# Inverse standard deviations of two layer norms by a GpSimd power instead of a ScalarE guess with VectorE corrections

## What was changed

Before, the inverse standard deviation is found in three parts: VectorE computes half of (variance + 1e-5); ScalarE takes its bits as an integer and gets a first guess by an exponential; VectorE applies two Newton corrections (six instructions for the batch of 16 in the first norm, four for each sequence in the second). After, GpSimd adds 1e-5 to the variance and raises the sum to the power -0.5, two instructions in each place. In the first norm they stand behind the builds of the first two key blocks; in the loop they stand at the start of GpSimd's round b, for sequence b-3. ScalarE's guesses and VectorE's corrections are gone; the waits go to the new semaphores.

```diff
@@ gpsimd
             for b in range(2):
                 build_keys(pool, b, b)
+            pool.wait_ge(mv1_done, B)
+            pool.tensor_scalar(safe_var1[:, :], mv1[:, :, 1], EPS, None, ALU.add).then_inc(safe1_done, 1)
+            pool.wait_ge(safe1_done, 1)
+            pool.wait_ge(cols_ready, 2)
+            pool.tensor_tensor(rstd1[:, :], safe_var1[:, :], power[:, :].broadcast_to([P, B]), ALU.pow).then_inc(rstd1_done, 1)
+
             pool.wait_ge(obias_done, 1)
...
+            def inverse_std(b):
+                pool.wait_ge(mv2_done, b + 1)
+                pool.tensor_scalar(safe_var2[:, :], mv2[:, 1:2], EPS, None, ALU.add).then_inc(safe2_done, 1)
+                pool.wait_ge(safe2_done, b + 1)
+                pool.tensor_tensor(rstd2[:, :], safe_var2[:, :], power[:, :], ALU.pow).then_inc(rstd2_done, 1)
+
             def keys_ahead(b):
+                if 0 <= b - 3 < B:
+                    inverse_std(b - 3)
                 for g in range(1, G):
@@ scalar
             for g in range(G):
-                if g == 2:
-
-                    act.wait_ge(rstd1_step, 1)
-                    act.activation(guess1[:, :], half_var1[:, :].bitcast(I32), ACT.Exp, scale=GUESS_SCALE,
-                                   bias=guess_bias[:, :]).then_inc(guess1_done, 1)
-
                 act.wait_ge(k_mm, g + 1)
...
-            def guess_inverse_std(b):
-
-                act.wait_ge(hv2_done, b + 1)
-                act.activation(guess2[:, :], half_var2[:, :].bitcast(I32), ACT.Exp, scale=GUESS_SCALE,
-                               bias=guess_bias[:, :]).then_inc(guess2_done, 1)
-
...
-                if 0 <= b - 2 < B:
-                    guess_inverse_std(b - 2)
@@ vector
             dve.wait_ge(mv1_done, B)
-            dve.tensor_scalar(half_var1[:, :], mv1[:, :, 1], EPS, 0.5, ALU.add, ALU.mult).then_inc(rstd1_step, 1)
-            dve.wait_ge(rstd1_step, 1)
-
-            dve.wait_ge(guess1_done, 1)
-            for n, (y, better) in enumerate(((guess1, rstd1), (rstd1, rstd1))):
-                dve.tensor_tensor(newton1[:, :], y[:, :], half_var1[:, :], ALU.mult).then_inc(rstd1_step, 1)
-                dve.wait_ge(rstd1_step, 3 * n + 2)
-                dve.tensor_tensor(newton1[:, :], newton1[:, :], y[:, :], ALU.mult).then_inc(rstd1_step, 1)
-                dve.wait_ge(rstd1_step, 3 * n + 3)
-                dve.scalar_tensor_tensor(better[:, :], newton1[:, :], 1.5, y[:, :], ALU.subtract, ALU.mult,
-                                         reverse0=True).then_inc(rstd1_step, 1)
-                dve.wait_ge(rstd1_step, 3 * n + 4)
+            dve.wait_ge(rstd1_done, 1)
...
-                dve.wait_ge(mv2_done, b + 1)
-                dve.tensor_scalar(half_var2[:, :], mv2[:, 1:2], EPS, 0.5, ALU.add, ALU.mult).then_inc(hv2_done, 1)
-
-            def newton_step(b, n):
...
-                dve.tensor_scalar(newton2[:, :], y[:, :], y[:, :], half_var2[:, :],
-                                  ALU.mult, ALU.mult).then_inc(rstd2_step, 1)
-                dve.wait_ge(rstd2_step, b * 4 + (2 * n + 1))
-                dve.scalar_tensor_tensor(rstd2[:, :], newton2[:, :], 1.5, y[:, :], ALU.subtract, ALU.mult,
-                                         reverse0=True).then_inc(rstd2_step, 1)
-
             def norm(b, k):
 
-                dve.wait_ge(rstd2_step, b * 4 + 4)
+                dve.wait_ge(rstd2_done, b + 1)
...
                 if 0 <= b - 3 < B:
-                    newton_step(b - 3, 0)
-                    newton_step(b - 3, 1)
                     norm(b - 3, b - 3)
```

More of the change, by code:

```diff
@@ L91, in flamingo_layer @@
     EPS = 1e-5
-    GUESS_SCALE = -0.5 * math.log(2.0) / 2 ** 23
-    GUESS_BIAS = 0.5 * math.log(2.0) * (126 - 0.043)
     ROW = 2 * D + 2
@@ L128, in flamingo_layer @@
         busy_src = sb("busy_src", [P, 512], BF16)
-        zero_col, guess_bias = sb("zero_col", [P, 1]), sb("guess_bias", [P, 1])
+        zero_col, power = sb("zero_col", [P, 1]), sb("power", [P, 1])
         before = sb("before", [P, P], BF16)
@@ L164, in flamingo_layer @@
         mv1 = sb("mv1", [P, B, 2])
-        guess1, half_var1, newton1, rstd1 = (
-            sb(n, [P, B]) for n in ("guess1", "half_var1", "newton1", "rstd1"))
-        guess2, half_var2, newton2 = (sb(n, [P, 1]) for n in ("guess2", "half_var2", "newton2"))
+        safe_var1, rstd1 = sb("safe_var1", [P, B]), sb("rstd1", [P, B])
+        safe_var2 = sb("safe_var2", [P, 1])
         w1_sb = sb("w1_sb", [P, E, F])
@@ L286, in flamingo_layer @@
         v_mm, vtail_mm, v_done, vtail_done = sem("v_mm"), sem("vtail_mm"), sem("v_done"), sem("vtail_done")
-        st1_done, mv1_done, rstd1_step, xn1_done = sem("st1_done"), sem("mv1_done"), sem("rstd1_step"), sem("xn1_done")
-        guess1_done = sem("guess1_done")
+        st1_done, mv1_done, safe1_done, rstd1_done, xn1_done = sem("st1_done"), sem("mv1_done"), sem("safe1_done"), sem("rstd1_done"), sem("xn1_done")
         xt_mm, xt_done = sem("xt_mm"), sem("xt_done")
@@ L298, in flamingo_layer @@
         at_mm, at_done = sem("at_mm"), sem("at_done")
-        wo_mm, x1_done, st2_done, mv2_done, hv2_done, rstd2_step, xn2_done = (
-            sem("wo_mm"), sem("x1_done"), sem("st2_done"), sem("mv2_done"), sem("hv2_done"), sem("rstd2_step"), sem("xn2_done"))
-        guess2_done = sem("guess2_done")
+        wo_mm, x1_done, st2_done, mv2_done, safe2_done, rstd2_done, xn2_done = (
+            sem("wo_mm"), sem("x1_done"), sem("st2_done"), sem("mv2_done"), sem("safe2_done"), sem("rstd2_done"), sem("xn2_done"))
         x2t_mm, x2t_done, lg_mm, lg_done = sem("x2t_mm"), sem("x2t_done"), sem("lg_mm"), sem("lg_done")
@@ L456, in _ @@
             pool.memset(zero_col[:, :], 0.0).then_inc(cols_ready, 1)
-            pool.memset(guess_bias[:, :], GUESS_BIAS).then_inc(cols_ready, 1)
+            pool.memset(power[:, :], -0.5).then_inc(cols_ready, 1)
             pool.memset(rep[:, :], 0.0).then_inc(zeroed, 1)
```

## The program it belongs to

```python
def _layernorm(x, axis=-1, eps=1e-05):
    m = jnp.mean(x, axis=axis, keepdims=True)
    v = jnp.var(x, axis=axis, keepdims=True)
    return (x - m) / jnp.sqrt(v + eps)

x = x + tanh(g_xattn[0]) * xattn(ctx, ctx, _layernorm(x), ...)   # queries from the normed x
x = x + tanh(g_ffn[0]) * ffn(_layernorm(x), ...)                 # top-1 of 8 experts, gelu
```

## Baseline

| What | Value |
|---|---|
| Times of 3 runs | 200.76, 206.25, 205.71 us (median 205.71) |
| The profiled execution | 200.74 us, span 199.0 us, mean granted clock 0.926 |
| TensorE matmul / weight load busy | 175.3 us (88%) / 147.0 us (74%) |
| VectorE busy | 135.2 us (68%), 531 instructions |
| ScalarE busy | 87.6 us (44%) |
| GpSimd busy | 73.2 us (37%), 122 instructions |
| Chain that ended last | TensorE 82%, VectorE 6%, ScalarE 4%, issue 3%, GpSimd 1% |

### One profiled run, no edit

One profiled execution on the slowest core, in us unless ns is written; L12 is line 12 of the kernel. 1 busy time (PEld: TensorE's weight loads), 2 busy tenths in 40 slices (PEclk: granted clock), 3 DMA queues, 4 the chain that ended last, 5 costly groups with the idle time before them and its releaser, 6 DMA issues.

```text
span 199.0 us, 4890 instructions
## 1 busy us (share of the span) xinstructions
PE 175.3 (88%) x1531; PEld 147.0 (74%) x1531; DVE 135.2 (68%) x531; ACT 87.6 (44%) x256; POOL 73.2 (37%) x122
## 2 busy tenths in 40 slices
PE   7779985999999999999999992878998899999930
PEld 3549754888888889788879882753597899999920
DVE  4879937467876887678887878253865776767430
ACT  0446564454444455444355440101466456556420
POOL 7343004732221158422573303000253354554550
PEclk9999999999999999999999997555589999999995
DMA  4889929000000001100020101661023433321000
GB/s 139 213 257 310 193 66 350 12 0 3 0 0 3 2 3 61 46 3 0 30 80 5 53 0 54 172 201 28 21 89 96 138 91 105 93 87 58 25 13 0
DMA packets 13236, 15.44 MB, mean 78 GB/s; under 512 B 2109, under 2 KB 9616, under 8 KB 13212
## 3 DMA queue, kind: packets, MB, share of 16 engines
q1 hardware_dynamic: 11708, 11.96, 21.0%
q0 software_dynamic: 1504, 3.17, 4.5%
HBM read 10.90 MB, written 4.68 MB: 78 GB/s over the span
## 4 chain that ended last, share of the span: by engine, by line
PE 82%; DVE 6%; ACT 4%; issue 3%; POOL 1%; DVEq 1%; ACTq 0%; POOLq 0%
PE ps L938 18%; PE ps_t L1047 10%; PE ps_t L860 10%; PE ps_e L1034 5%; PE ps_t L1034 5%; PE ps_e L844 4%; PE ps_t L871 4%; PE ps L887 4%; PE ps_t L754 2%; PE ps L883 2%; PE ps L891 2%; PE ps L924 2%; PE ps L739 2%; PE ps L793 2%; PE ps_t L770 2%
## 5 line engine op out<-in xcount | busy, mean ns | idle before, releaser
L938 PE MATMUL ps<-v_bd,probs 128*128 128x90 f32 (+2 forms) x320 | 43.2, 283 | 0.4 <-DVE rows L1199 0.4
L387 POOL TENSOR_TENSOR k_bd<-k_t,halfmask 128x512 f32<-128x512 f32 (+1 forms) x32 | 21.9, 708 | 54.6 <-PE ps_t L871 48.8
L938 PEld LDWEIGHTS ps<-v_bd,probs 128*128 128x128 f32 (+1 forms) x320 | 41.1, 203 | 0.8 <-DVE rows L1199 0.7
L675 ACT ACTIVATE probs<-ps_t 128x512 f32<-128x512 f32 (+1 forms) x48 | 23.2, 531 | 20.7 <-PE ps_t L871 20.7
L578 POOL DMA_INDIRECT out_rows<-res,tok x23 | 22.3, 970 | 24.4 <-DVE res L1424 18.7
L537 POOL DMA_INDIRECT row_table<-rows,slot_int x16 | 16.0, 1001 | 33.8 <-DVE slot_int L1286 30.7
L1047 PE MATMUL ps_t<-w_sb,hid 128*128 x184 | 24.8, 278 | 1.0 <-DVE yb L1415 0.9
L1047 PEld LDWEIGHTS ps_t<-w_sb,hid 128*128 128x128 f32 x184 | 22.4, 192 | 1.7 <-issue 1.5
L860 PE MATMUL ps_t<-q_t,k_bd 64*128 64x128 f32 (+1 forms) x320 | 22.1, 280 | 1.4 <-ACT probs L675 1.4
L860 PEld LDWEIGHTS ps_t<-q_t,k_bd 64*128 64x128 f32 (+1 forms) x320 | 18.8, 183 | 2.6 <-ACT probs L675 1.6
L1175 DVE TENSOR_REDUCE shift<-ps_e 128x12 bf16<-128x924 f32 x16 | 17.8, 1111 | 2.6 <-PE ps_e L844 2.6
(11 more groups left out here) (195 smaller groups left out, 299.8 us busy)
## 6 DMA issues: line engine op xcount, KB each, us to landing
ctx_t<-row_table SPq DMA_DIRECT2D x23, 129.0 KB
w_sb<-in_L_ffn_w SPq DMA_DIRECT2D x1, 2048.0 KB, 8.5
w_tile<-in_L_ffn_w SPq DMA_DIRECT2D x5, 256.0 KB, 2.6
row_table<-guard SPq DMA_DIRECT2D x1, 1032.0 KB, 11.4
x_sb<-in_x SPq DMA_DIRECT2D x4, 256.0 KB, 5.3
rows<-in_ctx SPq DMA_DIRECT2D x4, 154.0 KB
b_bc<-in_L_ffn_b SPq DMA_DIRECT2D x1, 512.0 KB, 5.8
out_rows<-res,tok POOLq DMA_INDIRECT x23
```

Of the source, the lines that this page charges most:

```text
L387: last = nc.gpsimd.tensor_tensor(k_bd[:, k % 2, part].rearrange("p (h l) -> p h l", h=HH), src[:, :, keys], mask[:, :, keys], ALU.mult)
L675: act.activation(probs[0:rows_used, b % 2, c0 * P:c1 * P], bank[3 + n][0:rows_used, 0:(c1 - c0) * P], ACT.Exp, scale=SCALE).then_inc(exp_d ...
L938: last = pe.matmul(place, probs[0:m, b % 2, c * P:c * P + P], values.broadcast_to([m, times, h1 - h0, HV]), start=(c == 0), stop=(c == CH ...
```

## On the chip

Slower: a run takes 10.7% more time than it did.

| | before | after |
|---|---|---|
| Median of 10 runs (lowest to highest) | 201.64 us (200.03 to 206.25) | 225.14 us (221.48 to 228.58) |
| Ratio to the kernel before | 1 | 1.1075, 95% interval 1.1000 to 1.1151 |
| Profiled execution, span | 200.74, 199.0 us | 221.03, 219.3 us |
| Mean granted clock | 0.926 | 0.837 |
| VectorE busy | 135.2 us | 117.7 us |

The kernel became 10 to 11.5% slower, although VectorE lost 17.5 us of work. Runs of one kernel lie up to 6 or 7 us apart, the longer ones mostly at a lower granted clock, and the ratio compares the faster runs of each kernel. First the page of the kernel after: its span, the busy times, and the granted clock in 40 slices of 5.5 us (9 is full, 5 is half).

A forecast was written before the change was run, and what follows sets the result against it. TensorE was taken to set the pace at about 5.7 us a sequence; stalls of 7.5 us and small terms summed to about 8 us on 205.7, a little less for stretched before times: 212.5 us, 206.5 to 219 in 8 of 10.

The forecast's parts named there:

- Direction and mechanism: Loop: GpSimd's power queues behind two row scatters after a routing group, so results come late; slower by over 2%, chance 0.83.
- a base 4 us too high: Kernel before: a median of 205.7 us, on which the forecast's added time was put.
- 7.5 + 0.6 + 0.5 and up to 1 us: Three stalls 7.5 us, two following sequences 0.3 each, dearer power 0.5, tail and first norms under 1 either way.
- The three stalls: Behind the first three routing groups, TensorE's shift products wait about 2.5 us each for the shift copy, 7.5 us.
- The pair with its hand-over: GpSimd's add and power after the scatters: 0.26 + 0.26 us, if a power costs no more than an addition.
- the forecast allowed 0.5: GpSimd's power: if dearer than an addition, it may add 0.5 us in all.
- A stall that lowers TensorE's clock: TensorE: stalls that lower its clock would end above the forecast; no size or separate chance given.
- the first norms were put at under 1 us: Tail and first norms: under 1 us either way expected.
- The extra 0.3 us in the round after a group: Sequences after the first and second routing group, with two more scatters in them: about 0.3 us added each.
- No gain from VectorE's shorter work: Ordinary sequences: VectorE loses 1 us of corrections, but that is slack beside TensorE, so nothing is counted.

## Afterwards

### Why the prediction was wrong

**Direction and mechanism were right, the size was not.** The forecast was 212.5 us, 6.8 us above 205.7, with a range up to 219; measured were 225.14 us, with a lowest run of 221.48. Ten runs put the kernel before at 201.64 us, so the growth was 23.5 us by medians and 20.3 us by the spans of the profiled executions. It was luck that a base 4 us too high brought the forecast nearer to the result. The terms of the forecast, 7.5 + 0.6 + 0.5 and up to 1 us, also add up to 8.6 or more, not to the 8 that it says, a slip too small to matter here.

**The main cause is the order in GpSimd's queue.** With the same instructions, and the add and power moved ahead of the row scatters, the stretch from the heads of sequence 6 to those of sequence 13, which holds all three late results, fell from 54.66 to 41.86 us, against 41.27 before: 12.8 of the 20.3 us by which the span had grown. The whole span fell from 219.3 to 201.6 us, 4.2 us of it by a difference in the clock at the start. With the first norms by the guess and the corrections both times, the same move brought the runs down from between 216.57 and 226.76 us to between 200.38 and 206.87. Of the growth of 20.3 us, 7.2 lie ahead of the heads of sequence 6, where the first norms are, 13.4 between the heads of sequences 6 and 13, and -0.3 behind them. In the changed kernel the pair stands behind two scatters of 1.25 and 0.98 us after each routing group. VectorE's norm then waited 3.90, 3.57 and 3.44 us for it, and TensorE 2.59, 2.27 and 2.09 us for the copy queued behind the norm.

**The three stalls were sized well.** They were put at 2.5 us each, 7.5 in all, and TensorE's idle time was 6.95 us. The pair with its hand-over is dearer than assumed, 0.96 us from the add's start at 83.68 to the norm at 84.64 instead of 0.52, because a power takes 0.57 us where each of four small additions takes about 0.26. That is 0.44 us at each of three stalls, 1.3 us in all, where the forecast allowed 0.5; with the 7.5 us it was still enough for the idle time measured.

**The step that failed: the sum held the waits and not what follows them.** A stall that lowers TensorE's clock was named as a way to end above and given no us. Between the heads of sequences 6 and 13, which hold the three stalls, the changed kernel took 54.66 us against 41.27 before, 13.4 us more. With 40 small matmuls put into each wait, the results as late as ever, that stretch took 48.06 us: so 6.8 us are the lateness itself and 6.6 us the clock, granted at 0.50 (1.2 of 2.4 GHz) for about 7 us after the first wait and 10 us after the second. The stall should have been priced about twice. The profile before the change already showed the sign, at the end of the loop: the clock fell during an idle time of 3.71 us of TensorE that ended at 123.67 us, and came back only at about 145.6 us, with TensorE busy for 3.59 to 4.63 us of every 5 in between.

The Trainium skill, TensorE: Matmul & The Clock Gate, section "What's actually happening", says that the throttled clock is the default and that activity releases it. The traces agree: with the small matmuls in the waits TensorE was granted 1.00 from 85 to 97 us, where the changed kernel had 0.50 at 88 to 91.

**A second step failed: the first norms were put at under 1 us.** One power on 16 values a partition takes 2.94 us, and VectorE's first norm began 1.95 us later, at 18.36 instead of 16.41. Behind it the clock fell too: at the heads of sequence 1 the three traces with this power lag 7.4, 3.2 and 3.3 us behind the kernel before, and the two others with the guess and the corrections 0.0 and 1.3 us. With the first norms alone put back on the guess and the corrections the span fell by 3.7 us, to 215.6, although the clock then fell behind all three stalls of the loop. No price had been worked out for 16 values, and additions, from which the power was priced, hardly grow with size (0.24 us on 1 value, 0.27 on 16 for the add here); the power grew by 158 ns with each value more.

**The extra 0.3 us in the round after a group was no cost of its own.** With the 40 small matmuls in the waits, and so at full clock, TensorE stood 0.18 and 0.16 us in these rounds for a late copy of the shifts, and the rounds took 6.06 and 6.17 us, against 6.38 and 6.39 in the kernel before.

**No gain from VectorE's shorter work was right.** With the first norms back on the guess and the corrections, and the loop's power ahead of the scatters, the ratio to the kernel before was 1.0008 (0.9981 to 1.0034), though each sequence loses about 1 us of VectorE work: the time was slack beside TensorE.

**What stays open.** All three traces with the power in the first norms drop to half clock at 35 to 36 us, and none of the three with the guess and the corrections does; the fall lies in an idle time of TensorE of 1.45 us, which all six have. In the profiled execution of the changed kernel this half clock lasted to about 48.9 us, in the other two to about 39 us, which is worth about 4 us, with the same program up to there. Why the clock falls there is not shown. The clock row of the first 15 us is open too: the three traces with that power show half clock at 10 to 15 us and the three others full clock, but the four matmuls of 128x308 took 2.39 us there in all six, so the row alone does not tell the pace there.

### What to carry to other kernels

Before moving a small operation to an engine with time to spare, find what stands ahead of it in that engine's queue when its input is ready, round by round, not in the ordinary round alone; here the remedy was to put it ahead of two DMA issues. Where the engine that sets the pace is TensorE, price a stall of some 2.5 us at the wait plus the stretch at half clock behind it: here five of six such stalls in two traces had one, of 7 to 10 us. Price a power on GpSimd by values a partition, not as one more small instruction.

### What the hardware showed that was not expected

A GpSimd power took 568 ns on 128x1 and 2941 ns on 128x16, while an add with a constant took 235 and 270 ns. Behind three idle times of TensorE of 2.1 to 2.6 us in a busy loop the granted clock was 0.50 twice in one trace and three times in another, and never where small matmuls filled them: the third idle time was 2.09 us in the first trace, with full clock behind it, and 2.26 us in the second, with half.
